# Attention on 8x8 query tiles of two heads, and a last stage by groups of 512 tokens

## What was changed

- Stage B takes 8x8 queries of two heads as one matrix of 128 rows: the query matrix is block diagonal (the other head's half is zero), the keys of a tile are 14x14 = 196 instead of 308, in two chunks of 98 instead of three of 110. The scores of one matrix use all 128 rows of TensorE; the product with v uses all 128 columns, and half of its result (each head's probabilities on the other head's values) is not read. There are 8 windows of v instead of 4, of 14 columns instead of 22. ScalarE instead of GpSimd arranges the queries, and it reads the result in two half copies per 8x8 tile. The spread of the reciprocals is one matmul of 512 columns instead of four transposes. Two small copies of the routing on VectorE go.
- In stage C the unused rows are cleared between the weight loads, from the highest turn down, and not after them. A spare block of rows is cleared as well.
- Stage D takes 512 tokens at a time. The weights are the stationary operand, so that the hidden layer comes out turned, and its 4 transposes a tile and their copy go. The gathered rows are added before the shared expert's result, two tiles ahead of it; it has 4 buffers of gathered rows a tile instead of 2.

```diff
+K_ID, K_BEFORE, K_UPTO, K_IOTA, K_P, K_GROUP, K_SAME, K_PLACE, K_END = 0, 128, 256, 320, 576, 577, 578, 706, 770
...
+Q_ROWS, Q_COLS, SIDE = 8, 16, 8
+K_ROWS, K_COLS = SIDE + KW - 1, SIDE + KW - 1
 KEYS = K_ROWS * K_COLS
-K_CHUNKS, K_PART = 3, 5 * K_COLS
+K_CHUNKS, K_PART = 2, KEYS // 2
...
+WINDOWS = IMG // SIDE
+FIRST_COL = [min(max(t * SIDE - KW // 2, 0), IMG - K_COLS) for t in range(WINDOWS)]
...
-                        for w in range(TILES_A_STRIP):
+                        for w in range(WINDOWS):
...
-        ps_s = [ps(f"ps_s{b}") for b in range(4)]
-        ps_t = ctx.enter_context(nc.psum_tensor("ps_t", [P, 2, CH], fp32))
-        ps_o, ps_x = ps("ps_o"), ps("ps_x")
+        ps_s = [ps(f"ps_s{b}") for b in range(3)]
+        ps_t = [ps(f"ps_t{b}") for b in range(2)]
+        ps_o = [ps(f"ps_o{b}") for b in range(2)]
+        ps_x = ps("ps_x")
...
-                def load_values(T):
-                    wait(sp, value_done, CC * (T - 2))
-                    s, t = divmod(T, TILES_A_STRIP)
-                    for c in range(K_CHUNKS):
...
-                        sp.dma_start(v[T % 3][0:n, c, :], v_win[t, at:at + n, :]).then_inc(v_in[T % 3], 16)
+                def load_values(n):
+
+                    wait(sp, value_done, 2 * (n - 3))
+                    s, t = divmod(n, WINDOWS)
+                    at = first_row(s) * K_COLS
+                    sp.dma_start(v[n % 4][0:K_PART, :, :], v_win[t, at:at + KEYS, :].rearrange("(c p) n -> p c n", p=K_PART)).then_inc(v_in[n % 4], 16)
...
-                    T, h = divmod(u, CC)
+                    T, w = divmod(u, CC)
                     s, t = divmod(T, TILES_A_STRIP)
...
+                    if w == 0 and t == 0:
                         pe.wait_ge(strip_in[s % 2], 16 * (s // 2 + 1))
-                        pe.wait_ge(q_tiled, CC * (s + 1))
-                    wait(pe, masked, 2 * (u - 1))
+                        pe.wait_ge(q_tiled, NH * (s + 1))
                     for a in range(2):
-                        at = slice(a * HD, (a + 1) * HD)
-                        nc.tensor.matmul(ps_s[u % 2 * 2 + a][:, 0:KEYS].rearrange("p (r c) -> p r c", c=K_COLS),
-                                         q_tile[s % 2][at, h, t, :],
-                                         k[s % 2][at, h, :, FIRST_COL[t]:FIRST_COL[t] + K_COLS], start=True, stop=True).then_inc(scored, 1)
+                        m, h = 2 * u + a, 2 * (w % 2) + a
+                        wait(pe, masked, m - 2)
+                        nc.tensor.matmul(ps_s[m % 3][:, 0:KEYS].rearrange("p (r c) -> p r c", c=K_COLS), q_tile[s % 2][:, h, t, :],
+                                         k[s % 2][:, h, :, FIRST_COL[t]:FIRST_COL[t] + K_COLS], start=True, stop=True).then_inc(scored, 1)
 
                 def turn_heads(u):
                     pe.wait_ge(exp_done, 2 * u + 2)
-                    wait(pe, turn_copied, u)
+                    wait(pe, turn_copied, u - 1)
                     for a in range(2):
                         for c in range(K_CHUNKS):
-                            last = nc.tensor.transpose(ps_t[0:K_PART, a, c * P:(c + 1) * P],
-                                                       prob[(2 * u + a) % 8][:, c * K_PART:(c + 1) * K_PART], ident)
+                            at = (K_CHUNKS * a + c) * P
+                            last = nc.tensor.transpose(ps_t[u % 2][0:K_PART, at:at + P], prob[(2 * u + a) % 8][:, c * K_PART:(c + 1) * K_PART], ident)
                     last.then_inc(turned, 1)
 
                 def value_heads(u):
-                    T, h = divmod(u, CC)
...
                     pe.wait_ge(turn_copied, u + 1)
-                    if h == 0:
-                        pe.wait_ge(v_in[T % 3], 16 * K_CHUNKS * (T // 3 + 1))
-                        wait(pe, o_copied, T)
-                    for c in range(K_CHUNKS):
-                        for a in range(2):
-                            last = nc.tensor.matmul(ps_o[a * HD:(a + 1) * HD, h * P:(h + 1) * P], v[T % 3][0:K_PART, c, (2 * h + a) * HD:(2 * h + a + 1) * HD],
-                                                    probT[u % 3][0:K_PART, a, c * P:(c + 1) * P], start=c == 0, stop=c == K_CHUNKS - 1)
+                    if w == 0:
+                        pe.wait_ge(v_in[n % 4], 16 * (n // 4 + 1))
+                        wait(pe, o_copied, 2 * (n - 1))
+                    for a in range(2):
+                        h = 2 * w + a
+                        for c in range(K_CHUNKS):
+                            at = (K_CHUNKS * a + c) * P
+                            last = nc.tensor.matmul(ps_o[n % 2][:, h * P:(h + 1) * P], v[n % 4][0:K_PART, c, h * P:(h + 1) * P],
+                                                    probT[u % 3][0:K_PART, at:at + P], start=c == 0, stop=c == K_CHUNKS - 1)
                     last.then_inc(value_done, 1)
...
-                        for h in range(CC):
-                            last = nc.tensor.transpose(ps_x[:, h * P:(h + 1) * P], inv_wide[T % 2][:, 2 * h:2 * h + 2, :].rearrange("p h d -> p (h d)"), ident)
-                        last.then_inc(spread, 1)
+                        nc.tensor.matmul(ps_x[:, :], k_sb[:, K_SAME:K_SAME + P], inv_wide[T % 2][:, :, :, :].rearrange("p h r c -> p (h r c)"),
+                                         start=True, stop=True).then_inc(spread, 1)
...
+                def tile_queries(s, h):
+
+                    act.wait_ge(q_in[s % 2], 16 * (s // 2 + 1))
+                    wait(act, scored, 2 * 16 * (s - 1))
+                    for a in range(2):
+                        at = slice(a * HD, (a + 1) * HD)
+                        nc.scalar.activation(q_tile[s % 2][at, h, :, a * HD:(a + 1) * HD].rearrange("p t (r c) -> p t r c", c=SIDE),
+                                             q[s % 2][at, h, :, :].rearrange("p r (t c) -> p t r c", c=SIDE), ACT.Copy).then_inc(q_tiled, 1)
...
-                    if T is not None:
-                        act.wait_ge(value_done, CC * (T + 1))
-                        wait(act, heads_done, T - 1)
-                        nc.scalar.activation(raw_o[T % 2][:, :], ps_o[:, :], ACT.Copy).then_inc(o_copied, 1)
+                    for half in range(2):
+                        T = tile_at(i, 3 + 2 * half)
+                        if T is not None:
+                            n = 2 * T + half
+                            act.wait_ge(value_done, 2 * (n + 1))
+                            wait(act, heads_done, T - 1)
+                            for a in range(2):
+                                at = slice(a * HD, (a + 1) * HD)
+                                nc.scalar.activation(raw_o[T % 2][at, :].rearrange("p (h r i c) -> p h r i c", h=CC, r=SIDE, c=SIDE)[:, :, :, half, :],
+                                                     ps_o[n % 2][at, :].rearrange("p (h a r c) -> p h a r c", a=2, r=SIDE, c=SIDE)[:, :, a, :, :], ACT.Copy).then_inc(o_copied, 1)
                     r = tokens_at(i, 5)
...
+                act.wait_ge(setup, 9)
+                for h in range(CC):
+                    tile_queries(0, h)
                 for i in range(-2, LAST):
                     if 0 <= i < UNITS:
                         copy_turned(i)
...
                     for a in range(2):
                         m = 2 * u + a
                         dve.wait_ge(scored, m + 1)
...
-                        nc.vector.tensor_tensor_reduce(score[m % 4][:, :], ps_s[u % 2 * 2 + a][:, 0:KEYS], mask[:, kind, :], -SCALE, 3e38, ALU.add, ALU.min,
+                        nc.vector.tensor_tensor_reduce(score[m % 4][:, :], ps_s[m % 3][:, 0:KEYS], mask[:, kind, :], -SCALE, 3e38, ALU.add, ALU.min,
...
                         wait(dve, ids_out[r % 2], 16 * TOPK * (r // 2))
-                        link(nc.vector.tensor_scalar(fits[:, :], slot[:, :], float(CAP), None, ALU.is_lt))
-                        nc.vector.tensor_copy(experts_of[:, r * TOPK:(r + 1) * TOPK], index_f[:, :])
-                        nc.vector.tensor_copy(slots_of[:, r * TOPK:(r + 1) * TOPK], slot[:, :])
+                        link(nc.vector.tensor_scalar(fits[:, :], slots_of[:, r * TOPK:(r + 1) * TOPK], float(CAP), None, ALU.is_lt))
...
-                        link(nc.vector.tensor_copy(index_f[:, :], index8[:, 0:TOPK]))
+                        link(nc.vector.tensor_copy(experts_of[:, r * TOPK:(r + 1) * TOPK], index8[:, 0:TOPK]))
...
-                for s in range(3):
-                    last = nc.vector.memset(v[s][:, K_CHUNKS - 1, :], 0.0)
-                last.then_inc(setup, 1)
-                for b in range(8):
-                    last = nc.vector.memset(prob[b][:, KEYS:K_CHUNKS * K_PART], 0.0)
...
+                for s in range(2):
+                    for a in range(2):
+                        nc.vector.memset(q_tile[s][a * HD:(a + 1) * HD, :, :, (1 - a) * HD:(2 - a) * HD], 0.0).then_inc(setup, 1)
...
-                def tile_queries(s):
-                    pool.wait_ge(q_in[s % 2], 16 * (s // 2 + 1))
-                    wait(pool, scored, 2 * 16 * (s - 1))
```

(205 more changed lines are left out.)

239 lines of the change are left out of this document (71 added, 168 removed).

## The computation

```
x: image 64x64, 512 channels; 8 heads of 64; all in fp32
h = layer_norm over channels(x)
q, k, v = split(depthwise_conv3x3(h @ w_qkv) + b_dw);  q, k = rotary(q), rotary(k)
for each pixel and head: softmax over the 7x7 window of keys around it (clipped at the border), times v
x = x + attention @ w_out + b_out
n = layer_norm(x), as 4096 tokens
route each token to its top 6 of 64 experts (softmax probabilities, normalised over the 6, capacity 768)
out = x + 0.5 * (two shared SwiGLU experts of 256, as one of 512)(n) + sum of 6 gates * expert SwiGLU(n)
```

## Baseline

| stretch of the span, us | what runs | TensorE busy | VectorE busy | ScalarE busy | granted clock |
|---|---|---|---|---|---|
| 120 to 560 | stage A, steady | 279.35 | 413.26 | 117.08 | 0.82 |
| 640 to 720 | start of stage B | 44.47 | 21.81 | 33.70 | 0.75 |
| 760 to 1220 | stage B, steady | 416.71 | 315.89 | 220.71 | 0.90 |
| 1300 to 2500 | stage C | 1152.24 | 350.34 | 288.87 | 0.97 |
| 2620 to 2900 | stage D, steady | 280.00 | 217.29 | 45.26 | 1.00 |

### Its profile

How to read it: one execution, slowest core, us unless ns; L and a number is a source line. 1 busy time by engine, 2 the same in 40 slices (tenths; PEclk the granted TensorE clock), 3 DMA queues, 4 the chain that set the end, 5 groups by cost and what they waited for, 6 DMA issues and landing times. The chain is left out here.

```text
span 2927.5 us, 37184 instructions
## 1 busy us (share of the span) xinstructions
PE 2499.7 (85%) x8875; PEld 1264.0 (43%) x8876; DVE 1610.3 (55%) x3033; ACT 815.6 (28%) x1838; POOL 1345.5 (46%) x1428
## 2 busy tenths in 40 slices
PE   6588578217899888965999999999999999799998
PEld 3244233104566555632444444444444444344443
DVE  5999989953676677672222222222222222167777
ACT  2333223005544444411222222222222222111111
POOL 3000000000244444376776777666776676345655
PEclk8889789568998999876999999999999999899999
DMA  4033041245333333115565454565456554656666
GB/s 141 18 86 86 0 97 33 61 109 165 129 114 86 105 112 115 61 48 202 182 228 181 149 174 152 196 224 183 140 167 214 189 181 162 233 175 212 212 207 187
DMA packets 178042, 418.50 MB, mean 143 GB/s; under 512 B 36899, under 2 KB 60707, under 8 KB 168228
## 3 DMA queue, kind: packets, MB, share of 16 engines
q1 hardware_dynamic: 92836, 244.75, 26.1%
q0 software_dynamic: 49408, 107.66, 12.5%
q10 hardware_dynamic: 35712, 65.03, 5.9%
HBM read 296.30 MB, written 121.01 MB: 143 GB/s over the span
## 5 line engine op out<-in xcount | busy, mean ns | idle before, releaser
L1003 POOL DMA_INDIRECT xg<-tn_d,quarter x864 | 817.4, 946 | 347.5 <-issue 257.8
L1036 PE MATMUL ps_u<-w,xT 128*128 x1728 | 784.7, 597 | 29.4 <-DVE xT L1142 29.2
L1147 DVE TENSOR_TENSOR h<-sg,ps_u 128x256 f32<-128x256 f32 x216 | 91.0, 421 | 804.8 <-ACT sg L1090 804.8
L1036 PEld LDWEIGHTS ps_u<-w,xT 128*128 128x128 f32 x1728 | 312.6, 191 | 346.7 <-issue 345.7
L231 PE MATMUL ps_q<-xn,wt 128*128 128x512 f32 x768 | 351.0, 619 | 119.3 <-DMA wt<-in_w_qkv 113.0
L342 DVE SCALAR_TENSOR_TENSOR acc<-raw,tp,acc 128x4096 f32<-128x4096 f32 x96 | 430.3, 4485 | 35.6 <-ACT acc L273 32.2
L1054 PE MATMUL ps_y<-w,hT 128*128 x864 | 406.1, 592 | 1.5 <-ACT hT L1085 1.5
L1218 POOL DMA_INDIRECT got<-rows_d,place x192 | 207.4, 1080 | 197.2 <-DVE place L1349 148.4
L850 POOL COPY q_tile<-q 128x512 f32<-128x512 f32 x32 | 18.3, 626 | 596.3 <-DMA q<-q_d 596.3
L231 PEld LDWEIGHTS ps_q<-xn,wt 128*128 128x128 f32 x768 | 153.1, 201 | 310.3 <-issue 188.5
L1142 DVE STREAM_TRANSPOSE xT<-xg 128x512 f32<-128x512 f32 x216 | 239.8, 1110 | 44.1 <-DMA xg<-tn_d,quarter 24.7
(11 more groups left out here) (177 smaller groups left out, 2835.8 us busy)
## 6 DMA issues: line engine op xcount, KB each, us to landing
w<-in_experts SPq DMA_DIRECT2D x64, 1536.0 KB
rows_d<-y ACTq DMA_DIRECT2D x216, 256.0 KB, 3.2
k<-k_d SPq DMA_DIRECT2D x8, 1792.0 KB, 12.1
v<-v_win SPq DMA_DIRECT2D x64, 220.0 KB
xg<-tn_d,quarter POOLq DMA_INDIRECT x864
v_win<-tmp SPq DMA_DIRECT2D x128, 88.0 KB
rows_d<-zero SPq DMA_DIRECT2D x10, 1024.0 KB, 4.3
xr<-in_x_tok SPq DMA_DIRECT2D x32, 256.0 KB, 2.7
```

The lines of the kernel that those rows point to most:

```text
L1003: nc.gpsimd.indirect_dma_start(out=xg[s][:, f, :], out_offset=None, in_=tn_d.rearrange("n (q c) -> (n q) c", q=QS), in_offset=bass.Indirec ...
L1036: last = nc.tensor.matmul(ps_u[s % 2][:, :], xT[s % 2][:, c * P:(c + 1) * P], w[:, bass.ds(slot, 1), c * 2 * F:(c + 1) * 2 * F].rearrange( ...
```

## Measured

The edit saved 3.2% of the run time.

The changed kernel took 2837.86 us (median of 4 runs, 2831.96 to 2841.5) against 2934.64 us: a ratio of 0.9675 with a 95% interval of 0.9648 to 0.9702. The profiled execution took 2836.41 us, its span is 2834.6 us, and the mean granted clock rose from 0.918 to 0.931.

| part of the span, us | before | after | difference | forecast |
|---|---|---|---|---|
| stage A | 646.0 | 660.2 | +14.2 | +12 |
| stage B up to the first store of finished tokens | 92.6 | 79.2 | -13.4 | -4 |
| stage B, the next 26 rounds | 489.9 | 415.8 | -74.1 | +3 for all 32 rounds |
| stage B, the rest | 107.1 | 106.3 | -0.8 | 0 |
| stage C and the change to D | 1212.8 | 1214.0 | +1.2 | -3 |

The account below looks back on a forecast made before the run. It took VectorE's convolutions to pace stage A, TensorE in program order to bound stage B, and TensorE to be always busy in stage D. Terms +12 -4 +3 -3 -14 +2 -9 gave -13 us: 2920 us, between 2885 and 2952.

Parts of the forecast that it names:

- The attention stage was to come out about level: Stage B: 4 us less ahead of its first scores, otherwise near level at +3 us.
- The matmuls get 0.15 us dearer a unit: Stage B, TensorE: products 0.80 to 1.02 us, scores 0.72 to 0.87, transposes -0.22; +0.15 us a unit.
- The wait for VectorE gives back 0.9 us a round: Stage B: the token transposes' 2.03 us wait shrinks about 0.9 us through shorter masks and two copies fewer.
- The start of the attention stage gains 4 us: Start of stage B: 0.7 MB less is loaded ahead of its first scores, about -4 us.
- Stage A pays 12 us for twice as many stores: Stage A: 64 stores; each buffer's store grows by eight issues, about 3 us; four tiles give +12 us.
- Early clearing gains 3 us: Change from stage C to D: clearing early frees it of about 3 us.
- The last stage gains 21 us: Stage D: -14 us for transposes, +2 for turning four tiles first, -9 at the end with rows added ahead.
- the hidden-layer transposes that are gone (12 forecast): Stage D: four transposes, about 0.43 us, go from each of 32 tiles, -14 us; turning four tiles first costs +2.

## Review

### Why the prediction had the direction and missed the size

The kernel became 97 us faster (2934.64 to 2837.86); 2920 was forecast, between 2885 and 2952. The attention stage was to come out about level (4 us less at its start, 3 us more in its rounds), and it became 88 us shorter. The main cause is its steady part: 26 rounds, each of four units (scores, transposes and products with v) and the projection, norm and routing of 128 tokens, took 415.8 us instead of 489.9. That has three parts of about 23, 21 and 30 us:

- TensorE's matmuls on the whole array, where the old kernel ran scores and products in pairs on half of its rows or columns. The old kernel with only VectorE's work made as light as the change makes it ran the 26 rounds in 438.9 us at a clock of 0.99; the changed kernel needs 23 us less. With the products with v alone put back on the two column halves, the changed kernel lost 20.6 us in these rounds, so the overhead of half arrays can be most of it.
- VectorE's lighter work (masks of 360 ns instead of 475, two copies fewer). With it alone put back, the rounds took 436.6 us, 21 us more, and the wait of TensorE's token transposes, for the sum on VectorE that frees their bank, rose from 1.35 to 2.0 us a round.
- TensorE's clock, 0.91 before and 1.00 after. Either half of the change alone recovers nearly all of it: from 489.9 us, the new TensorE part alone (VectorE's work as before) leads to 436.6 us (clock 0.99), the lighter VectorE alone to 438.9 us (clock 0.99). Each of these is over 50 us, where the same step is worth 21 to 23 us once the clock is up. The difference, about 30 us, is put down to the clock. This is an estimate, as the two halves could also overlap; the rounds' own lengths, 18.84 us in the mean and 17.65 at the full clock, give 31 us.

The runs side by side, over their 26 rounds; a fall is a stretch at half the clock, and a round is measured from token transposes to token transposes:

| kernel | products with v on | wait a round, us | most rounds at the full clock, us | falls, us in all | 26 rounds, us |
|---|---|---|---|---|---|
| before | halves | 1.8 | 17.6 | 10, 89 | 489.9 |
| changed | whole array | 1.35 | 16.0 to 16.5 | 0 | 415.8 |
| changed, products put back on halves | halves | 0.9 | 17.0 | 0 | 436.4 |
| changed, VectorE's work put back | whole array | 2.0 | 16.9 to 17.05 | 3, 10 | 436.6 |
| before, VectorE's work made lighter | halves | 1.1 | 16.6 | 1, 10 | 438.9 |
| changed, both put back | halves | 1.1 | 17.1 | 0 | 441.6 |
| changed, both put back, VectorE's mask over 500 columns | halves | 2.0 | 18.1 | 13, 99 | 514.6 |

Step by step:

**The matmuls get 0.15 us dearer a unit: the step that failed.** The forecast was 1.02 us for the eight products at full width and 0.87 for the four scores, and it gave no working for them; they are nearer to the old groups' times scaled by their columns (0.80 x 8/6 = 1.07, 0.72 x 784/616 = 0.92) than to what came. With the transposes 0.22 us cheaper, a unit was to take 0.15 us more. It went from 2.22 to 2.00 us: products 0.80 to 0.90, scores 0.72 to 0.66, transposes 0.70 to 0.44. (The forecast's 0.87 us for the old transposes is how long the group lasts, and not the time from start to start.) The old groups ran on half arrays in pairs, and each carried an overhead that such a scaling takes along. A price without it can be read where the whole array is in use: in the last stage eight matmuls of 512 columns follow each other at 3.43 us, 0.107 us for 128 columns. By that the eight products are 0.86 us, the four scores of 196 columns 0.66 and the four transposes 0.43, which is what the trace has, within 0.04 us. The old products in six paired passes would be 0.64 by it and took 0.80; the old scores in two passes of 308 would be 0.52 and took 0.72. So each half-array group paid 0.16 to 0.20 us. The run with the products put back on halves shows the same: 1.02 us instead of 0.90, the whole-array scores right behind them 0.77 instead of 0.66, and the whole-array group right ahead of them 0.10 us more (the projection 3.53 instead of 3.43). The Trainium skill, "TensorEngine Tiling (Array Packing)", section "Key Properties", says that a change of the tiling mode drains TensorE; the trace agrees, with 0.11 us on the first whole-array group after a half-array one.

**The clock was left out of the sum: the second step that failed.** The forecast took the clock of the attention stage as given. In the old kernel the granted clock fell to 0.50 (1.2 GHz) after a wait of about 2.0 us for VectorE, ten times in the 26 rounds and for 3.4 to 13.7 us, so that a round of 17.6 us became one of 21.7 where the fall lasted 10 us. No wait longer than 2.3 us was needed for that. A wait of 2.0 us a round with matmuls on the whole array left the clock at 0.99, with three falls of 3.4 us; half-array groups with a wait of 0.9 to 1.1 us left it at 0.99 to 1.00, with one fall in three runs; half-array products together with a wait of 2.0 us, made by widening VectorE's mask to 500 columns, brought it back to 0.90, and the kernel to 2940.51 us, 0.3% above the old one. So what the runs show is an interaction: falls were frequent only where both were there. The two kernels with frequent falls also have the longest rounds at the full clock (17.6 and 18.1 us; most of the others' took at most 17.1), and no run separates that from the two conditions. The Trainium skill, "TensorE: Matmul & The Clock Gate", section "A second HAM failure mode: psum-queue depth-cycling", tells of a kernel that cycles through PSUM banks and whose clock swings because TensorE idles shortly but often between groups of matmuls. The old kernel's falls look alike; the run with whole-array groups and the same waits at 0.99 shows that the idling alone was rarely enough here.

**The wait for VectorE gives back 0.9 us a round: about half came.** It fell from 1.8 to 1.35 us a round in the mean, and from 2.03 to 1.38 in the rounds compared. With VectorE's work alone made lighter it fell to 1.1; TensorE's shorter groups gave a part back. And VectorE's relief was booked only as that wait, while the clock's recovery that hung on it was not.

**The start of the attention stage gains 4 us: right, but the rounds behind it were not looked at.** Up to the bias product it gained 4.35 us; another 9 us came in the rounds of the first strip, which carry no earlier tokens: 11.3 us became 9.4, with shorter units and without a wait of 1.48 us a round for the single output bank, which is double after the change. In the 26 steady rounds the old kernel had that wait only once.

**Stage A pays 12 us for twice as many stores: right.** 64 stores took 28.0 to 29.1 us where 32 took 15.1 to 15.9, and the stage grew by 14.2 us; VectorE's wait ahead of a convolution went from 4.96 to 8.17 us. (Eight more stores of 0.48 us are 3.8 us and not the 3 of the forecast; the wait grew by 3.2.)

**Early clearing gains 3 us: the place was right, the sum was not.** The change from the experts to the last stage shrank from 6.8 to 2.5 us, but the clears now stand among the experts' loads, and the whole stretch came out at 1214.0 instead of 1212.8 us. Where in it the gain went was not isolated.

**The last stage gains 21 us: right, 20.1.** After the last product 3.3 us remain instead of 13.2, less 2.5 us of new waits for VectorE among the last products; the rest, 12.7 us, answers to the hidden-layer transposes that are gone (12 forecast).

### What to carry to other kernels

Price a group of matmuls from rows with the same use of the array: a group in pairs on half arrays carries an overhead of its own, and filling the array with half of the result unused can be the cheaper way (0.90 against 1.02 us here). Where the granted clock of a stage is below 1.00, find what TensorE did ahead of each fall, and ask whether the change removes one of those conditions; the clock's gain comes on top of the shorter work, and here nearly all of it came with either condition removed (0.91 to 0.99). Count small transfers by number as well as by bytes: 64 stores of 56 KB took nearly twice as long as 32 of 88 KB.

### What the runs showed of the hardware

The granted clock of TensorE fell to half ten times in 26 rounds of a stage in which the engine was busy nine tenths of the time and never waited over 2.3 us (mean clock 0.91). With the same waits and a slightly lower busy time, 386 of 437 us, but whole-array groups, it fell three times, for 3.4 us each (0.99). A half-array group also made the next, whole-array group 0.11 us longer, and the one ahead of it 0.10 us. SyncE's small stores took 0.44 to 0.50 us each whether they moved 56 or 88 KB.
